# An unread 512-column product per group in the experts' pass, and own rows loaded four turns ahead

### What is the reference?

```python
x = h.reshape(T, D)                                   # D = 64
probs = softmax(x @ gate_w + gate_b); idx = argmax(probs)      # one of 8 experts
pos = place of the token among those of its expert; kept = pos < C
buf = zeros((E, C, D)).at[idx, pos].set(x, mode='drop')
hmid = relu(einsum('ecd,edf->ecf', buf, w1) + b1)     # 64 -> 256
ybuf = einsum('ecf,efd->ecd', hmid, w2) + b2          # 256 -> 64
y = nan_to_num(ybuf[idx, min(pos, C - 1)] * (prob * kept), posinf=1e4, neginf=-1e4)
out = h_before_layernorm + y
```

### What was edited?

In `experts` each turn gets one more product, ahead of the hidden layer: the identity's first 64 columns are its weights, 512 columns of the second layer's weights stream through, and the result goes to the unused upper half of the bank of the transposes, where nothing reads it. In `combine` the buffers of the own rows and their semaphores become four instead of two, and the load for group g+4 is asked for where that for group g+2 was.

```diff
+        def pe_idle(pe, turn):
+
+            nc.tensor.matmul(ps_t[turn.odd][C:P, :], ident[:, 0:C], w2[:, 0:4, :, :].rearrange("p e h c -> p (e h c)"), start=True, stop=True)
+
...
                     if on(e, turn, 1):
                         pe_xt(pe, turn.on(1))
+                    pe_idle(pe, turn)
                     pe_hidden(pe, e, turn)
...
-        got = sb("got", [P, 4, RT, C])
-        xg, res = [sb(n, [P, 2, RT, C]) for n in ("xg", "res")]
+        got, xg = [sb(n, [P, 4, RT, C]) for n in ("got", "xg")]
+        res = sb("res", [P, 2, RT, C])
...
-        x_in, stored = [[sem(n + "0"), sem(n + "1")] for n in ("x_in", "stored")]
-        got_in = [sem(f"got_in{i}") for i in range(4)]
+        stored = [sem("stored0"), sem("stored1")]
+        x_in, got_in = [[sem(f"{n}{i}") for i in range(4)] for n in ("x_in", "got_in")]
...
         def sync_load(sp, turn):
-            u, g = turn.odd, turn.g
-            need(sp, end.sem, (g - 2) * end.per + end.per)
-            sp.dma_start(xg[:, u, :, :], x_t[bass.ds(g, 1)].rearrange("g t p c -> p (g t) c")).then_inc(x_in[u], 16)
+            r, g = turn.r, turn.g
+            need(sp, end.sem, (g - 4) * end.per + end.per)
+            sp.dma_start(xg[:, r, :, :], x_t[bass.ds(g, 1)].rearrange("g t p c -> p (g t) c")).then_inc(x_in[r], 16)
...
-            dve.wait_ge(x_in[u], turn.half * 16 + 16)
-            c.did(tt(res[:, u, :, :], over[:, :, :], xg[:, u, :, :], ALU.add))
+            dve.wait_ge(x_in[r], turn.quad * 16 + 16)
+            c.did(tt(res[:, u, :, :], over[:, :, :], xg[:, r, :, :], ALU.add))
...
-                sync_load(sp, at(0))
-                sync_load(sp, at(1))
+                for g in range(4):
+                    sync_load(sp, at(g))
...
-                    ahead = turn.on(2)
+                    ahead = turn.on(4)
```

### What did one profiled run look like?

One profiled execution on the slowest core, in us unless ns is written; L12 is line 12 of the kernel. 1 busy time (PEld: TensorE's weight loads), 2 busy tenths in 40 slices (PEclk: granted clock), 3 DMA queues, 4 the chain that ended last, 5 costly groups with the idle time before them and its releaser, 6 DMA issues. The chain is left out here.

```text
span 11040.5 us, 240540 instructions
## 1 busy us (share of the span) xinstructions
PE 9099.0 (82%) x81314; PEld 6248.1 (57%) x81314; DVE 6052.6 (55%) x17569; ACT 3577.4 (32%) x6611; POOL 4401.9 (40%) x7166
## 2 busy tenths in 40 slices
PE   7999999987888888885998899799799588999400
PEld 5666666664555555553665566566566366777300
DVE  7888888866666666664333333333333376444322
ACT  4555555544555555552111111111111121222100
POOL 4656555544555555552000110001100176555655
PEclk9999999998999999996999999999999787555555
DMA  0000000000000000000000000000000012445599
GB/s 7 13 12 13 12 12 12 11 15 10 15 15 15 15 15 15 15 15 13 2 2 2 2 2 2 3 2 2 3 2 2 15 48 40 36 35 35 48 49 58
DMA packets 428783, 176.43 MB, mean 16 GB/s; under 512 B 367831, under 2 KB 407451, under 8 KB 428315
## 3 DMA queue, kind: packets, MB, share of 16 engines
q0 software_dynamic: 28928, 29.68, 8.5%
q1 hardware_dynamic: 398716, 139.05, 5.1%
q10 hardware_dynamic: 672, 0.80, 0.0%
HBM read 100.33 MB, written 94.77 MB: 18 GB/s over the span
## 5 line engine op out<-in xcount | busy, mean ns | idle before, releaser
L644 POOL TENSOR_SCALAR k_rows<-kt,head_mask 64x196 f32<-64x196 f32 x3840 | 1692.6, 458 | 1290.5 <-ACT kt L522 1264.2
L569 DVE TENSOR_REDUCE row_max<-bank 128x8 f32<-128x392 f32 x1024 | 576.3, 563 | 971.8 <-PE bank L448 960.2
L532 ACT COPY probs_t<-bank 128x512 f32<-128x512 f32 x1024 | 600.5, 586 | 1406.1 <-PE bank L459 1382.0
L448 PE MATMUL bank<-k_rows,q_rows 128*64 128x392 f32 x3840 | 1002.9, 547 | 4.8 <-POOL k_rows L644 4.5
L472 PE MATMUL bank<-v_blk,probs_t 128*64 128x18 f32 x16384 | 924.8, 214 | 0.7 <-DVE oa L595 0.7
L472 PEld LDWEIGHTS bank<-v_blk,probs_t 128*64 128x64 f32 x16384 | 822.8, 138 | 168.0 <-issue 159.4
L1518 POOL TENSOR_SCALAR f_d_ends<-f_dps,f_cnow 128x64 f32<-128x64 f32 x56 | 24.0, 445 | 1952.5 <-DVE f_dps L1432 1952.5
L368 POOL TENSOR_TENSOR ln_rstd<-ln_var,neghalf 128x4 f32<-128x4 f32 x512 | 519.5, 1015 | 578.9 <-DVE ln_var L345 578.9
L2069 POOL DMA_INDIRECT e_rows<-sorted_rows,e_index x512 | 533.1, 1041 | 436.8 <-DVE e_index L2061 298.4
L459 PE MATMUL bank<-ident,probs 128*128 128x128 f32 x4096 | 636.2, 278 | 62.8 <-ACT probs L526 62.4
L572 DVE TENSOR_TENSOR probs<-bank,row_max 128x392 f32<-128x392 f32 x1024 | 581.9, 568 | 106.5 <-DVE row_max L569 0.5
(11 more groups left out here) (393 smaller groups left out, 18184.2 us busy)
## 6 DMA issues: line engine op xcount, KB each, us to landing
answers<-e_res SPq DMA_DIRECT2D x128, 128.0 KB, 3.9
first<-xo SPq DMA_DIRECT2D x256, 49.0 KB
xa<-shifted_in SPq DMA_DIRECT2D x256, 49.0 KB
second<-xo SPq DMA_DIRECT2D x256, 49.0 KB
r_xg<-x_tokens SPq DMA_DIRECT2D x49, 256.0 KB, 2.8
sorted_rows<-r_packed SPq DMA_DIRECT2D x49, 256.0 KB, 2.1
c_xg<-x_tokens SPq DMA_DIRECT2D x49, 256.0 KB, 21.8
out<-c_res SPq DMA_DIRECT2D x49, 256.0 KB, 15.6
```

What stands on the lines that cost most here:

```text
L448: i = nc.tensor.matmul(ps_s[p % 2][HALF * half:HALF * half + HALF, 0:KEYS], q_rows[:, u, w, :], rows_of(group)[:, u, w, :, :].rearrange("p ...
L532: nc.scalar.copy(probs_t[:, p % 2, :, :].rearrange("p a b -> p (a b)"), ps_pt[p % 2][:, :]).then_inc(pt_ready, 1)
L569: nc.vector.tensor_reduce(row_max[:, p % 2, :], s, AX.X, ALU.max).then_inc(max_ready, 1)
L644: i = nc.gpsimd.tensor_scalar(rows_of(group)[0:C, u, windows, h, :], src_k, head_mask[:, h:h + 1], 1.0, ALU.mult, ALU.mult)
```

### How fast was the old version?

| | |
|---|---|
| time, median of 3 | 11017.24 us (11014.63 to 11019.92) |
| profiled execution | 11042.21 us, span 11040.5 us |
| busy share of the span | PE 82%, DVE 55%, ACT 32%, POOL 40% |
| granted clock, mean | 0.871 |
| gathers of the experts' pass, issue to landing | 4.1 us median |
| gathers of the last pass, issue to landing | 12.3 us median |
| own rows of the last pass, issue to landing | 21.8 us median |

### What happened to the run time?

New time over old: 0.9952, so close to no change.

The changed kernel takes 10971.32 us (median of 6 runs, 10925.73 to 10979.78) against 11017.77 us before (11014.63 to 11019.92): a ratio of 0.9952, 95% interval 0.9935 to 0.9969, so 46 us faster. 150 us had been forecast, and the time lies inside the forecast range. The runs now spread over 54 us, where the kernel before spread over 5, and the time goes with the granted clock of the run: the fastest had a mean of 0.908 over the whole kernel, the three slowest 0.899.

The account below looks back on a forecast made before the run. The experts' pass was taken as bound by TensorE at half clock, then, with the clock lifted, by a loop through the gathers. 11017 - 130 (experts' pass) - 20 (last pass) = 10867 us, range 10750 to 10990.

Parts of the forecast that it names:

- what bounds the pass: Experts' pass: TensorE sets the pace, busy for 200.00 of 200 us at a granted clock of 0.50.
- the product lifts the clock: Experts' pass: one added 512-column product per turn brings TensorE to 2.4 GHz, its turn to some 4.6 to 5 us.
- the loop that stops the gain: Experts' pass: bias add, search, gathers and landing, 13.0 us in two turns, hold a turn near 6.55 us, saving 130 us.
- the landing: Experts' pass: time from the last gather's issue until its rows arrive, put at 4.1 us within the 13.0 us loop.
- I think the added stretch of streaming lifts it: Experts' pass: clock leaves 0.50 for its upper level, as other passes with 512-column products run at 1.00.
- 1.7 us had been counted for it: Experts' pass: cost of the added product per turn at half clock; 218 us over 128 turns if the clock stays.
- asking for the own rows earlier: Last pass: mostly moves the 359.9 us wait from the own rows to the gathers; counted as 20 us gained.
- the spare 0.06: Last pass: DMA engines 0.94 busy, so 0.06 of 707 us bounds the gain near 40 us.

### Why was the prediction right on the direction and three times too large?

**The main cause of the outcome.** The kernel became 46 us faster because the product added to each turn of the experts' pass, which nobody reads, lifts TensorE's clock from 0.50 to its upper level for most of that pass. It did not become 130 us faster there, as forecast, because the clock does not stay up. A TensorE at the upper level needs 5.1 us for a turn and runs into rows that are not gathered yet; it waits, and after some of these waits the clock falls back. A turn at the lower level then costs 9.7 us with the product, against 7.58 without it. In the trace 21 of 125 turns were such, and the rest took 6.79 us. The sum by these: (7.58 - 6.79) x 128 = 101 us gained, 21 x (9.7 - 6.79) = 61 us given back, 40 left; in the traces the pass became 43.5 us shorter. With the product made twice per turn, which leaves shorter waits, the clock stayed at 1.00, and the kernel took 10911.3 us, 60 us less than the change. With half of the gathers left out and the search for their rows made a group earlier, TensorE had next to nothing to wait for, the clock stayed at 1.00, and a turn took 5.09 us. In the changed kernel itself, where the third expert's gathers land in 2.5 us instead of 4.9 (medians), the clock was 1.00 from 9600 to 9650 us.

**Right: what bounds the pass, and that the product lifts the clock.** Busy for 200 of 200 us at half clock, TensorE set the pace, and one more dense product brought the upper level within the third turn. With the product alone, and the last pass left as it was, the kernel took 10982.6 us, a ratio of 0.9965 (0.9948 to 0.9982); with the last pass changed and no product, the clock of the experts' pass stayed at 0.50. The Trainium skill, on the page "TensorE: Matmul & The Clock Gate", section Part 1 on the clock gate, says that the throttled state is the default and that activity releases it. Here the measurement draws that closer: a TensorE that the profile counts as busy for 200 of 200 us stayed at 0.50 in the pass before, and the same pass with one more product did not.

**Nearly right: the loop that stops the gain.** The prediction traced it from the end of a turn through the bias add, the search, four gathers and their landing to the transposes two turns later: 13.0 us, from which it sized a turn at 6.55 us or more (half of 13.0 is 6.5). Apart from the turns that ran wholly at the lower level, a turn took 6.79 us on average, and with the product twice, where the clock did not fall, 6.71; there the rows of a group had landed 13.5 us (median) after the loop's start. The term that was too small is the landing. The prediction took the median of all gathers, 4.1 us, but TensorE waits for the last of the four, and that one took 5.1 us (median) in the trace before and 5.4 with the product once or twice; 0.9 us of this came back, as the last gather was issued 8.0 us after the loop's start with the product twice, instead of 8.9. What the loop cost beyond the 6.55 us is some 30 us of the sum ((6.79 - 6.55) x 128).

**Wrong: "I think the added stretch of streaming lifts it".** The step took the clock as a switch that is thrown once, up or not. The same paragraph of the prediction had the loop in which TensorE must wait, 6.55 us a turn against 4.6 to 5 us of work, and put nothing on what these waits do to the clock. The 21 turns at the lower level cost about 61 us. The product was also mis-sized there: 1.7 us had been counted for it at the lower clock, and such a turn is 2.2 us longer than before (9.74 against 7.57). On the same page, in the section "HAM oscillation — how this bites in real kernels", the Trainium skill describes a kernel that waits for its next transfer longer than it computes and starts each tile at the lower clock. The trace agrees in kind, with a wait of 2.79 us and then a turn of 9.74 us; but here the wait was shorter than the products ahead of it (5.2 us), and not every wait was followed by such a turn.

**Wrong in size: the last pass.** 20 us had been put down for asking for the own rows earlier. Alone it made no measurable difference: 11014.1 us, a ratio of 0.9997 (0.9987 to 1.0006), which leaves room for a gain of about 14 us at most. The reasoning held, that VectorE's wait for these rows would only move, though not to the gathers alone: in the changed kernel VectorE waited 317 us of 450 us for the stores, which leave by the same queue as the own rows, and with four result buffers as well it went back to waiting for the own rows (300.7 us), with the pass at 683 and 684 us. (The prediction has the gathers in that queue too; the trace has them in another one, GpSimd's.) That the transfers set the pace throughout is read from the DMA engines' share, 0.94 in either trace; it was not tested by moving fewer bytes. And the share is the time that packets take, which differed nearly fourfold at the same 36 GB/s in the experts' pass before (0.15 and 0.58), so the spare 0.06, which the prediction took as a bound near 40 us, was no measure of what could be won.

**Luck.** That the time still lies inside the forecast range, 10750 to 10990 us, is owed to the width of that range. The steps that make up the sum missed by about 60, 30 and up to 20 us, all to the same side.

**Still open.** Which wait drops the clock is not settled. Of the 21 turns at the lower level 16 came after waits of 1.5 to 3.4 us, but 29 other waits of 1.5 us or longer were not followed by one, and with the rows searched for four groups ahead instead of three a stretch of 100 us stayed at 1.00 with TensorE idle for 24 us of it. So whether the second product keeps the clock up by shortening the waits or by its own columns was not separated.

### What carries over to other kernels?

Where a change lifts TensorE's clock, work out who delivers the next operands at the new pace before counting the gain: here a TensorE that overtook its gathers ran 21 of 125 turns wholly at the lower level, and the extra work was then paid at half clock. And a wait that is long in the profile need not be worth its length: in a pass whose DMA engines were 0.94 busy, 360 us of waits for one load went over to other transfers when the load was asked for earlier, and the kernel gained nothing that could be measured.

### What had not been expected of the hardware

A TensorE with hardly a gap in the profile stayed at half clock through a pass of 980 us, and a kernel that gave it 512 more columns per turn, which nobody reads, ran faster. Twice that was faster still: 0.9896 of the time before, against 0.9952 with one. A gather's time from issue to landing is no constant either, in the same code with the same number of bytes: 4.1 us at 7.58 us a turn, 9.2 us where the search ran four groups ahead and the DMA engines were up to 0.92 busy, and 2.5 us for the rows of the third expert, before the change as after.
